# Another order of VectorE's instructions in the attention step: gate arithmetic behind maximum 14, x1 sum behind maximum 13, its statistics behind maximum 14

## The diff under test

In VectorE's step the five gate instructions of `gate_row` and the one of `gate_part` move from around maximum 13 to behind maximum 14 and the x1 statistics; the x1 sum moves from behind maximum 14 to behind maximum 13; its statistics follow maximum 14; `gate_total` and `gate_inverse` now follow maximum 15. No instruction is added or removed.

```diff
                     peak(st, 12)
-                    gate_row(st)
                     peak(st, 13)
-                    gate_part(st)
-                    peak(st, 14)
-                    gate_total(st)
                     if st.has("output"):
                         b = st.buf("output")
                         st.after("d3_ps", "output")
                         st.after("resid", "output")
                         row = x1[:, bass.ds(st.row("output"), 1), :].rearrange("p o d -> p (o d)")
                         nc.vector.tensor_tensor(row, turn[1][0:TOK, 0:D], row, ALU.add).then_inc(S["x1"], 1)
+                    peak(st, 14)
+                    if st.has("output"):
                         dve.drain()
                         nc.vector.bn_stats(stat2[b][:], row)
                         dve.drain()
                         nc.vector.bn_aggr(mv2[b][:], stat2[b][:]).then_inc(S["mv2"], 1)
+                    gate_row(st)
+                    gate_part(st)
+                    peak(st, 15)
+                    gate_total(st)
                     gate_inverse(st)
-                    peak(st, 15)
                     gate_share(st)
```

## What the kernel has to compute

```python
x = x + attention(layernorm(x), ctx, ctx)          # 16 heads, d_head 16, output projection Wo
logits = layernorm(x) @ router_w.T + router_b
vals, idx = top_k(logits, 2); gates = softmax(vals)
pos = cumsum(onehot(idx)) - 1                      # place of a token in its expert
kept = pos < capacity                              # capacity 500
gates = where(kept, gates / (sum(gates * kept) + 1e-9), 0)
packed[idx * capacity + pos] = layernorm(x)
h = gelu(packed @ w1 + b1); out = (h @ w2 + b2) gathered and weighted by gates
x = x + out
```

## The kernel as it stood

| | |
|---|---|
| median of 3 runs | 1106.98 us (1106.44 to 1109.27) |
| profiled execution | 1109.16 us, span 1107.4 us |
| busy in the span | PE 949.7 us (86%), DVE 664.1 (60%), ACT 596.4 (54%), POOL 550.9 (50%) |
| one step, 380.66 to 398.27 us | 17.61 us: PE 16.92 busy, DVE 13.24, ACT 12.22, POOL 11.50; granted clock 1.00 |
| 200 to 540 us, L649 (maxima), 309 of them | mean 526 ns; 72.2 us idle before them, 71.9 of it behind `peak_ps` of TensorE |
| 200 to 540 us, L690 / L692 / L694 (gate) | mean 1466 / 148 / 160 ns |
| 200 to 540 us, L764 / L766 / L768 (x1 sum, statistics) | mean 416 / 428 / 182 ns |

### Its profile

The page is one execution under the profiler, slowest core; times in us unless marked ns, Lnnn a source line. Parts: engine busy times, 40 slices in busy tenths (PEclk is TensorE's granted clock), DMA queues, the critical chain, the costliest instruction groups (busy, mean ns, idle before and its releaser), DMA issues. The chain is left out here.

```text
span 1107.4 us, 24845 instructions
## 1 busy us (share of the span) xinstructions
PE 949.7 (86%) x8740; PEld 833.6 (75%) x8740; DVE 664.1 (60%) x1663; ACT 596.4 (54%) x1346; POOL 550.9 (50%) x641
## 2 busy tenths in 40 slices
PE   2535799999999999999997983499999999999993
PEld 1534688888878888887876772388988989899892
DVE  3223377777777777777774753066566565675651
ACT  1403466766767676676764651245555555555551
POOL 4622356666666666666663335303444334553345
PEclk9767889999999999999998985599999999999997
DMA  4465455656565565655654400425556545556433
GB/s 148 141 173 139 133 159 147 157 129 155 131 150 143 139 152 131 153 135 148 151 148 118 111 26 21 135 67 132 151 135 162 131 118 156 136 138 157 120 62 38
DMA packets 126286, 143.30 MB, mean 129 GB/s; under 512 B 45523, under 2 KB 103815, under 8 KB 126244
## 3 DMA queue, kind: packets, MB, share of 16 engines
q1 hardware_dynamic: 91036, 119.02, 40.0%
q0 software_dynamic: 31168, 15.48, 9.0%
q10 hardware_dynamic: 4040, 8.26, 2.1%
HBM read 60.24 MB, written 26.84 MB: 79 GB/s over the span
## 5 line engine op out<-in xcount | busy, mean ns | idle before, releaser
L649 DVE TENSOR_REDUCE neg_max<-peak_ps 100x1 f32<-100x362 f32 x512 | 262.4, 527 | 187.5 <-PE peak_ps L859 186.1
L536 ACT ACTIVATE probs<-score_ps 120x400 f32<-120x400 f32 (+1 forms) x384 | 194.0, 508 | 107.1 <-PE score_ps L839 103.2
L859 PE MATMUL peak_ps<-k_all,q_stack 96*100 96x362 f32 x512 | 187.8, 372 | 17.6 <-DMA k_all<-k_all 15.5
L839 PE MATMUL score_ps<-q_stack,k_all 128*120 128x200 f32 (+1 forms) x768 | 158.3, 289 | 34.3 <-DMA q_stack<-neg_max_t 33.1
L1242 ACT ACTIVATE hidden<-hid_ps,b_sb 128x500 f32<-128x500 f32 x128 | 86.6, 676 | 162.5 <-PE hid_ps L1181 145.0
L839 PEld LDWEIGHTS score_ps<-q_stack,k_all 128*120 128x120 f32 (+1 forms) x768 | 124.4, 189 | 57.9 <-issue 32.3
L1339 POOL DMA_INDIRECT out_x<-rows_out,token x64 | 144.0, 2249 | 29.0 <-issue 29.0
L1334 POOL TENSOR_TENSOR token_f<-spare,tags 125x4 f32<-125x4 f32 x16 | 10.5, 658 | 200.0 <-ACT rows_out L1232 195.6
L859 PEld LDWEIGHTS peak_ps<-k_all,q_stack 96*100 96x100 f32 x512 | 88.4, 174 | 25.1 <-DMA k_all<-k_all 16.3
L1301 DVE TENSOR_TENSOR hid_l<-hidden,hid_h 128x500 fp32r<-128x500 f32 x128 | 85.8, 671 | 34.3 <-ACT hid_h L1244 33.2
L1197 PE MATMUL out_ps<-k_all,hid_h 128*125 128x256 f32 x512 | 94.7, 283 | 3.0 <-DVE hid_l L1301 3.0
(11 more groups left out here) (145 smaller groups left out, 2155.0 us busy)
## 6 DMA issues: line engine op xcount, KB each, us to landing
x_all<-in_w SPq DMA_DIRECT2D x16, 1024.0 KB, 6.1
w_raw<-in_w SPq DMA_DIRECT2D x16, 1024.0 KB, 5.7
q_stack<-q_hl SPq DMA_DIRECT2D x256, 50.0 KB, 3.0
ctx_in<-in_ctx_t SPq DMA_DIRECT2D x32, 362.0 KB, 4.4
k_all<-k_h SPq DMA_DIRECT2D x128, 90.5 KB, 2.5
k_all<-k_l SPq DMA_DIRECT2D x128, 90.5 KB, 2.1
k_all<-k_all SPq DMA_DIRECT2D x64, 181.0 KB, 2.6
packed<-zeros ACTq DMA_DIRECT2D x8, 1007.8 KB
```

Of the source, the lines that this page charges most:

```text
L536: nc.scalar.activation(probs[u % RING][0:n, :], score_ps[u % 2][0:n, 0:4 * TOK], ACT.Exp).then_inc(S[f"exp{u}"], 1)
L649: nc.vector.tensor_reduce(neg_max[b][:, h:h + 1], peak_bank(b, h + (h > 1))[0:TOK, 0:KEYS_EVEN], AXIS_X, ALU.max, negate=True).then_inc(S[ ...
L839: last = mm(score_ps[u % 2][0:n, at:at + 2 * TOK], k_stack[b][:, p, t, k0:k0 + n], q_stack[b][:, p, t, :, :].rearrange("p e t -> p (e t)") ...
L859: mm(peak_bank(b, h + (h > 1))[0:TOK, 0:KEYS_EVEN], q_stack[b][0:PART_ROWS, p, t, e, :], k_stack[b][0:PART_ROWS, p, t, :], start=True, sto ...
```

## A guess before measuring

TensorE was taken to set the pace in the attention stage. Two vanishing waits, 0.44 us per step over about 29 steps, gave 12.8 us; less 2.5 us, 10 us: 1097 us, range 1090 to 1106.

## Timing with the edit

Faster: a run takes 1.6% less time than it did.

| | before | after |
|---|---|---|
| median, same chip | 1106.71 us (1102.55 to 1109.27) | 1088.55 us (1086.60 to 1091.14) |
| ratio | | 0.9841, 95% interval 0.9803 to 0.9879 |
| span of the profiled execution | 1107.4 us | 1087.8 us |
| transposed maxima of the 4th to the 28th batch | 154.46 to 576.84 us: 17.60 us a step | 157.14 to 560.71 us: 16.82 us a step |
| first matmul of the experts | 705.67 us | 690.64 us |

The kernel is 1.6% faster. By the two profiles, the 24 regular steps give 18.8 us. Up to the 4th batch the kernel after is 2.7 us behind, and the emptying of the pipeline takes 1.1 us more; the first number is scatter at least in part, as that point lay between 154.0 and 157.1 us in the seven profiles of this study, at 154.0 in one that keeps the whole change.

What follows compares the result with a forecast made beforehand.

Steps and rivals of the forecast that it cites:

- The main cause: VectorE's first gate instruction (L690) lasts 1.51 us, about 1.35 us of it waiting for GpSimd's key subtraction, delaying maximum 13.
- 8.5 us in 19.3 steps, 0.44 us per step: TensorE's listed waits for GpSimd's normalized row (5.8 us) and the x1 sum (2.7 us), both expected to vanish.
- About 29 steps: Steps with these attention stages over which the gain per step was counted, giving 12.8 us.
- 2.5 us for waits that reappear elsewhere: Discount taken off the 12.8 us for waits returning at other places, leaving 10 us.
- The steps of the chain before the sum: On VectorE: maximum 13 starts near 396.5, the x1 sum ends near 397.4 instead of 399.21, 1.8 us earlier.
- The wait for VectorE's count of tokens (`places`): TensorE's wait of 3.8 us over 340 us, lying ahead of the change and expected to stay.
- The waits for the sum and for the normalized row: TensorE's waits of 2.7 us and 5.8 us over 340 us, both expected to vanish.
- VectorE's 3.7 us of idle per step: Reading of VectorE's own idle time in an attention step, said not to lie at the place of the change.
- The slower way that was named: Moved L690 waits on GpSimd's normalization, maximum 15 over 1 us later, TensorE loses 0.3 us per step; 1116 us, slower 0.07.

## Looking back

### Why the prediction had the way right and the size too small

The prediction was 1097 us with a range of 1090 to 1106; measured were 1088.55 us, a gain of 18.2 us against the 10 forecast.

**The main cause was named rightly.** The gain comes from the first gate instruction (L690, on 100x2 values), which no longer collides with GpSimd's key subtraction. In 22 steps before, it started about 0.2 us behind the subtraction, stood for 1.5 us and ended with it (397.44 against 397.42 us); after the change its median is 128 ns. Moving the gate instructions alone, with the x1 sum left behind maximum 14, gave 1091.44 us, a ratio of 0.9868, within its interval the full gain. With the changed kernel kept and an instruction like it put back behind maximum 12, the time was 1109.39 us; with an instruction of one SBUF input there instead it was 1091.43 us. The Trainium skill, in "SBUF — State Buffer", section "SBUF: two separate sides", says that a VectorE operation with two SBUF inputs and a GpSimd operation that reads SBUF take a shared port pair as an exclusive lock, and that whoever starts first holds it for its whole instruction. The traces agree: two inputs beside the 1.73 us subtraction took a median of 1506 ns, one input 145 ns, and the maxima, which read PSUM, their usual 0.53 us. Another VectorE instruction with two SBUF inputs (L681) took 1.17 to 1.75 us in the 5 executions that began inside such a subtraction, and 0.19 us in the 22 that began just before one.

**The failed step is the size: "8.5 us in 19.3 steps, 0.44 us per step".** The prediction named two waits of TensorE, for the x1 sum and for the row that GpSimd normalizes, and took the idle time listed before the waiting matmuls as their price. Measured were 17.60 us against 16.82 us, 0.78 us per step over 24 steps, 18.8 us. The listed idle time leaves out the overlap that a waiting matmul loses: in one step, where the x1 sum was waited for, 0.22 us of idle went, but the matmuls on either side moved together by 0.41 us. On average over 18 steps the stretch with the x1 wait shortened by 0.40 us and the one with GpSimd's row by 0.52 us, together 0.92 instead of 0.44. A stretch in which nothing was listed, up to the transpose of the maxima, gave 0.07 more. Against that, 0.13 us per step came back at maximum 0, mostly where VectorE turns its loop (a step of 17.1 us after two of 16.6). That makes 0.86 us in those 18 steps; the first two of the 24 gained nothing.

**Steps counted and discount.** "About 29 steps" was too many: 24 regular steps carry the gain. In the two profiles the start of the pipeline and its emptying took 3.8 us more together, some of it scatter. The "2.5 us for waits that reappear elsewhere" was near what maximum 0 took back: 0.13 us per step, an estimated 3 us in 24. So 1097 us came of a price per step that was half of the true one, and the too many steps made up for a part of it.

**The steps of the chain before the sum held.** The x1 sum was forecast to end 1.8 us earlier; measured from the start of GpSimd's subtraction it ends 1.7 us after instead of 3.5, so 1.8 us. The wait for VectorE's count of tokens (`places`) was forecast to stay, and was 3.8 us before and 3.9 after. The waits for the sum and for the normalized row, forecast to vanish, did. One reading was off without anything resting on it: VectorE's 3.7 us of idle per step were those before its maxima alone; in the step from 380.66 us it was idle for 4.4 of 17.6 us.

**What the prediction had not seen** is how little the order of the sum matters as long as the collision stays. With the sum and its statistics moved ahead and the gate instructions left, the kernel took 1105.28 us, a ratio of 0.9983 (0.9960 to 1.0006): the wait for the sum vanished and TensorE waited for maximum 15 instead, 6.1 us in 340. VectorE was late as a whole. And 1.27 us of plain reductions at the old place of the collision, in the changed kernel, gave 1106.07 us, hardly less than before the change. So it is VectorE's lateness behind maximum 12 that sets the step, whatever fills the time. The slower way that was named, the first gate instruction held up by GpSimd's normalization of x1 at its new place, didn't occur: its longest execution was 160 ns.

Open: whether the expert stage's 4.5 us in the two profiles has anything to do with the change. Its length ranged over 397.2 to 401.7 us between kernels that all run the same instructions there, and the changed kernel with one small VectorE instruction added was at 399.0 us in one form and 399.6 us in the other. About half of the 4.5 us goes with the clock: from the first expert's first matmul to the second's it took 21.2 us before and 18.8 after, at a mean granted clock of 0.71 and 0.82. Why the clock differed there wasn't tried.

### What to carry to other kernels

Look for instructions whose time is out of proportion to their size, and see what another engine does in exactly that stretch: the 100x2 operation of 1.5 us that ended with a GpSimd instruction was here a wait that counts as busy. Put small VectorE operations with two SBUF inputs where GpSimd rests, and fill GpSimd's long instructions with work that reads PSUM. To price a wait on a pipelined TensorE, take the distance between the starts of the matmuls around it and compare it with a place or a run that has no wait; here the listed idle time was about half (0.44 of 0.92 us per step). Where one engine is late as a whole, as VectorE was here, removing one of the waits for it moves the wait to the next place: the lateness itself has to go.

### What the runs showed of the hardware

- The granted clock was 1.00 in the 24 regular steps before and after, so none of the gain there is the clock's.
- A VectorE instruction of 0.13 us became 1.5 us beside a GpSimd subtraction of 1.73 us, while the subtraction kept its length within 0.01 us in the median over all seven kernels. Where a two-input instruction began just before such a GpSimd instruction, it kept its own 0.19 us.
- Once in three steps, as often as VectorE turns its loop, VectorE stood idle for 0.35 us and TensorE waited 0.52 us (at 377.15 us). Before the change TensorE's wait at this place was 0.2 us, also once in three steps, but no step of the three stood out by more than 0.1 us: the stretch with GpSimd's row was the shorter in the same step.
- In the emptying of the pipeline one and the same step took 15.4 us before, 17.7 after and 20.2 with the gate instructions moved alone, in stretches with a mean granted clock of 1.00, 0.95 and 0.86 (33 to 38 us, two steps). TensorE's waits in them add up to 2.4, 2.8 and 2.7 us. What moves the clock there wasn't tried, nor whether it makes the spread of some microseconds between runs of one kernel.
